# Second layer: moments, ratio and final sum on VectorE, scalings and silu on ScalarE, total on TensorE

**Trace summary.** The page is one execution under the profiler, slowest core; times in us unless marked ns, Lnnn a source line. Parts: engine busy times, 40 slices in busy tenths (PEclk is TensorE's granted clock), DMA queues, the critical chain, the costliest instruction groups (busy, mean ns, idle before and its releaser), DMA issues.

```text
span 692.5 us, 11020 instructions
## 1 busy us (share of the span) xinstructions
PE 498.2 (72%) x2877; PEld 364.2 (53%) x2878; DVE 510.9 (74%) x1025; ACT 317.0 (46%) x654; POOL 430.2 (62%) x640
## 2 busy tenths in 40 slices
PE   0036649876699999999999987566777664899910
PEld 0036644543377667667766766344444433788900
DVE  6955555783789999998999974888888896344545
ACT  4978745653346556656655644323332221233321
POOL 3033371532578888888888885777778851255644
PEclk9998889985799999999999998777877898899965
DMA  7100003001000000000000000000000001777862
GB/s 286 42 0 2 1 1 126 1 0 61 1 0 2 0 0 0 0 0 0 0 0 0 1 1 0 5 12 15 17 16 15 15 24 46 208 218 233 246 183 93
DMA packets 23180, 32.40 MB, mean 47 GB/s; under 512 B 3428, under 2 KB 14311, under 8 KB 22632
## 3 DMA queue, kind: packets, MB, share of 16 engines
q1 hardware_dynamic: 14216, 15.97, 7.0%
q10 hardware_dynamic: 6624, 11.28, 5.7%
q0 software_dynamic: 2304, 4.74, 2.0%
HBM read 24.55 MB, written 7.43 MB: 46 GB/s over the span
## 4 chain that ended last, share of the span: by engine, by line
PE 32%; DVE 30%; POOL 14%; issue 12%; DMA 4%; ACT 3%; DVEq 3%; POOLq 0%; SPq 0%; ACTq 0%
PE zbank L1022 12%; DVE arena L1454 12%; PE glbank L1135 4%; POOL x_sorted L638 3%; POOL arena L525 3%; DMA routed<-in_w_routed 3%; PE zbank L922 2%; PE zbank L924 2%; ACT arena L736 2%; PE ybank L1031 2%; DVE arena L1649 2%; PE ybank L940 1%; PE xbank L1125 1%; PE zbank L1125 1%; DVE spectra L1150 1%
## 5 line engine op out<-in xcount | busy, mean ns | idle before, releaser
L1454 DVE TENSOR_TENSOR arena<-zbank,spectra 128x384 f32<-128x384 f32 (+3 forms) x128 | 139.2, 1149 | 23.6 <-PE zbank L1022 23.6
L1022 PE MATMUL zbank<-arena,const 128*128 128x512 f32 x192 | 96.0, 638 | 15.8 <-DVE arena L1454 15.4
L1031 PEld LDWEIGHTS ybank<-const,arena 128*128 128x128 f32 x768 | 93.4, 197 | 21.4 <-DVE arena L1464 12.7
L1031 PE MATMUL ybank<-const,arena 128*128 128x128 f32 x768 | 94.0, 280 | 4.9 <-DVE arena L1464 4.9
L1022 PEld LDWEIGHTS zbank<-arena,const 128*128 128x128 f32 x192 | 35.4, 198 | 62.6 <-issue 45.3
L922 PE MATMUL zbank<-arena 128*32 128x64 f32 x128 | 22.1, 277 | 64.2 <-POOL arena L525 64.2
L791 ACT COPY glbank<-b_rows 128x1024 f32 (+1 forms) x32 | 32.5, 1017 | 75.3 <-DVE arena L1476 75.3
L525 POOL COPY arena<-arena 32x256 f32<-32x256 f32 x32 | 27.1, 846 | 61.0 <-DVE arena L1278 59.4
L659 POOL DMA_INDIRECT y_routed<-arena,ids x40 | 38.3, 959 | 42.1 <-ACT arena L899 41.8
L596 POOL TENSOR_TENSOR arena<-arena 128x768 f32<-128x768 f32 x32 | 58.1, 1817 | 9.7 <-DVE arena L1454 9.2
L1045 PE MATMUL glbank<-w_glu,arena 128*128 (+1 forms) x256 | 60.9, 381 | 0.3 <-ACT glbank L791 0.3
(11 more groups left out here) (234 smaller groups left out, 1178.6 us busy)
## 6 DMA issues: line engine op xcount, KB each, us to landing
routed<-in_w_routed ACTq DMA_DIRECT2D x42, 256.0 KB
arena<-x_sorted SPq DMA_DIRECT2D x40, 64.5 KB
routed<-in_x SPq DMA_DIRECT2D x1, 2048.0 KB, 10.2
arena<-in_x SPq DMA_DIRECT2D x1, 2048.0 KB, 7.8
arena<-y_routed SPq DMA_DIRECT2D x8, 256.0 KB, 5.0
out<-arena SPq DMA_DIRECT2D x8, 256.0 KB, 2.0
const<-in_const SPq DMA_DIRECT2D x1, 1088.0 KB, 5.0
routed<-in_w_routed SPq DMA_DIRECT2D x1, 1024.0 KB, 4.9
```

The costliest lines, as they stand in the source:

```text
L1022: mm = pe.matmul(zbank[:, m, :], fwd[m], zn[:, u, :, :], start=True, stop=True)
L1031: mm = pe.matmul(ybank[1 - u][:, c * P:(c + 1) * P], acc[:, 1 - u, m, c * H:(c + 1) * H], inv[:, m, :], start=False, stop=(c == C - 1 and ...
L1454: dve.tensor_tensor(dst.rearrange("p k (c h) -> p k c h", c=n), zbank[:, :, 0:n * H].rearrange("p k (c h) -> p k c h", c=n), sp_d.unsqueez ...
```

**Starting point.**

| stretch, us | what | PE | DVE | ACT | POOL | granted clock |
|---|---|---|---|---|---|---|
| 509 to 528 | one batch of the second layer, busy us | 12.87 | 15.90 | 5.51 | 15.16 | 0.75 |
| 547 to 566 | the batch before the last | 13.54 | 15.86 | 3.85 | 11.51 | 0.91 |
| 588 to 662 | the 40 routed tiles | 66.36 | 34.12 | 23.20 | 37.39 | 0.95 |
| 662 to 692 | tail | 0.00 | 16.29 | 5.04 | 13.72 | 0.50 |

**Reference program.**

```python
x = x + s0 * g0                       # end of layer 0
xn = layernorm(x)
# s: RWKV time mixing
xm = xn * time_mix + shift(xn) * (1 - time_mix)
k = exp(minimum(xm @ Wk.T, 60)); kv = k * (xm @ Wv.T)
wkv, wk = causal_decay_conv(kv), causal_decay_conv(k) + 1e-9
s = (sigmoid(xm @ Wr.T) * wkv / wk) @ Wo.T
# g: silu of a mixture of experts, top 1 of 8, and a shared expert
top_id, score = argmax(xn @ gate.T), sigmoid(max(xn @ gate.T))
shared = (silu(xn @ sg.T) * (xn @ su.T)) @ sd.T
routed = swiglu of expert top_id, on xn * score
x = x + s * silu(shared + routed)
```

**Modification.** GpSimd's chain of small variance steps before the power goes to VectorE as six steps; its scaled rows, and VectorE's first half of the mix, go to ScalarE, and the product L651 goes to VectorE. The minimum is taken after the exponential, in place. ScalarE also takes the bonus term of the denominator with its 1e-9, and the shared expert's gate uses `Silu` in place of `Tanh` and a second product. In the tail two TensorE products with the identity sum both parts into one PSUM bank per batch, and VectorE does the last addition. The diff, cut to its core:

```diff
+EXP_60 = float(np.exp(np.float32(60.0)))
...
+        tot_banks = [ybank[0][:, :], ybank[1][:, :], glbank[:, 0, :], glbank[:, 1, :], zbank[:, 0, :], zbank[:, 1, :],
+                     zbank[:, 2, :], xbank[:, :]]
...
+            def token_rstd(n, u):
+                pool.wait_ge(nstats, MOMENTS * (n + 1))
+                if at_least(n, 2):
+                    pool.wait_ge(xn1_ready, C * (n - 1))
+                pool.tensor_tensor(rs[:, u, 2, :], moments[:, u, 5, :], pconst[:, 0, 0, :], ALU.pow).then_inc(nrstd, 1)
+                pool.wait_ge(nrstd, NRSTD * n + 1)
+                pool.tensor_tensor(rs[:, u, 0, :], rs[:, u, 2, :], pconst[:, 3, 0, :], ALU.mult).then_inc(nrstd, 1)
+                pool.tensor_tensor(rs[:, u, 1, :], rs[:, u, 2, :], moments[:, u, 3, :], ALU.mult).then_inc(nrstd, 1)
...
-                    pool.wait_ge(xs_ready, 2 * (n - 1))
-                pool.tensor_tensor(xs[:, u, :, 0:H], xn1[:, u, :, :],
-                                   sc[:, u, 1, :].unsqueeze(2).broadcast_to([P, C, H]), ALU.mult).then_inc(xs_ready, 1)
                 pool.tensor_tensor(xs[:, u, :, H], id_f[:, ds(n * C, C)], pconst[:, 6, 0, :], ALU.mult).then_inc(xs_ready, 1)
...
                 if n + 2 < B:
-                    rstd(nstats, nrstd, n + 2, u)
+                    token_rstd(n + 2, u)
                 scatter(n, u)
                 if n + 1 < B:
                     scaled(n + 1, 1 - u)
-                pool.wait_ge(wkv_step, WKV * (n + 1))
-                pool.tensor_tensor(ratio, num, den, ALU.mult).then_inc(ratio_ready, 1)
                 if n + 3 < B:
...
-            for b in range(B):
-                pool.wait_ge(gated, b + 1)
-                pool.tensor_tensor(x1[:, b, :, :], x1[:, b, :, :], gat[:, b, :, :], ALU.add).then_inc(final_step, 1)
...
+            def scale_mix(n):
+                if at_least(n, 1):
+                    act.wait_ge(kvr_psum, n)
+                act.activation(xm, ybank[0][:, :], ACT.Identity, scale=cols[:, 4:5]).then_inc(xm_scaled, 1)
...
+            def scale_rows(n, u):
+                act.wait_ge(sc_ready, 2 * (n + 1))
+                if at_least(n, 2):
+                    act.wait_ge(scattered[u], 16 * C * (n // 2))
+                for c in range(C):
+                    act.activation(xs[:, u, c, 0:H], xn1[:, u, c, :], ACT.Identity,
+                                   scale=sc[:, u, 1, c:c + 1]).then_inc(rows_scaled, 1)
...
             def second(n, u):
-                act.wait_ge(kmin_ready, n + 1)
+                act.wait_ge(kvr_psum, n + 1)
                 if at_least(n, 1):
                     act.wait_ge(wkv_step, WKV * n)
-                act.activation(ek, kmin, ACT.Exp).then_inc(ek_ready, 1)
+                act.activation(ek, zbank[:, 0, :], ACT.Exp).then_inc(ek_ready, 1)
                 if at_least(n, 1):
                     act.wait_ge(rw_ready, n)
                 act.activation(tr, zbank[:, 2, :], ACT.Tanh, scale=0.5).then_inc(tr_ready, 1)
-
-                def gate_tanh(f):
+                act.wait_ge(wkv_step, WKV * n + 1)
+                act.activation(den, ek, ACT.Identity, scale=dcol[:, 2:3], bias=tiny[:, 0:1]).then_inc(ek_first, 1)
+
+                def gate_silu(f):
                     act.wait_ge(gu_psum, 2 * n + f + 1)
                     if f or at_least(n, 1):
-                        act.wait_ge(ffn_step, 2 * (2 * n + f))
-                    act.activation(tg, glbank[:, 0, :], ACT.Tanh, scale=0.5).then_inc(tg_ready, 1)
-                gate_tanh(0)
+                        act.wait_ge(ffn_step, 2 * n + f)
+                    act.activation(tg, glbank[:, 0, :], ACT.Silu).then_inc(tg_ready, 1)
+                gate_silu(0)
                 if at_least(n, 1):
                     take_outputs(n - 1)
                 if follows(n, 1):
                     best_tanh(n + 1, 1 - u)
                 if follows(n, 2):
                     norm1(n + 2, u)
-                gate_tanh(1)
-                if not follows(n, 1):
+                gate_silu(1)
+                if follows(n, 1):
+                    scale_rows(n + 1, 1 - u)
...
                     take_turned(n + 2, u)
+                    scale_mix(n + 2)
...
             for b in range(B):
                 act.wait_ge(tot_ready, b + 1)
-                act.activation(gat[:, b, :, :], gat[:, b, :, :], ACT.Silu).then_inc(tot_silu, 1)
+                act.activation(gat[:, b, :, :], tot_banks[b].rearrange("p (c h) -> p c h", c=C),
+                               ACT.Silu).then_inc(tot_silu, 1)
...
+            def shared_part(b):
+                pe.matmul(tot_banks[b], ident[:, :], fo[:, b, :, :], start=True, stop=False)
+
+            def routed_part(b):
+                pe.wait_ge(routed_back[b], 16)
+                pe.matmul(tot_banks[b], ident[:, :], gat[:, b, :, :], start=False, stop=True).then_inc(tot_ready, 1)
+            pe.wait_ge(hr_ready, NT)
+            for b in range(4):
+                shared_part(b)
+            pe.wait_ge(tile_copied, NT)
+            pe.wait_ge(ytok_ready, NT)
+            for b in range(4, 6):
+                shared_part(b)
+            routed_part(0)
+            shared_part(6)
+            routed_part(1)
+            shared_part(7)
+            for b in range(2, B):
+                routed_part(b)
...
+            def token_moments(n, src, u):
+                if at_least(n, 2):
+                    dve.wait_ge(nrstd, NRSTD * (n - 1))
+                for c in range(C):
+                    dve.bn_stats(stats[:, u, c, :], src[:, c, :]).then_inc(bstats, 1)
+                w = MOMENTS * n
+                m = [moments[:, u, i, :] for i in range(6)]
+                dve.wait_ge(bstats, C * (n + 1))
+                dve.tensor_tensor(m[0], stats[:, u, :, 1], stats[:, u, :, 4], ALU.add).then_inc(nstats, 1)
+                dve.tensor_tensor(m[1], stats[:, u, :, 1], stats[:, u, :, 4], ALU.subtract).then_inc(nstats, 1)
+                dve.tensor_tensor(m[2], stats[:, u, :, 2], stats[:, u, :, 5], ALU.add).then_inc(nstats, 1)
+                dve.wait_ge(nstats, w + 2)
+                dve.tensor_scalar(m[3], m[0], -0.5 * H ** 0.5, None, ALU.mult).then_inc(nstats, 1)
+                dve.scalar_tensor_tensor(out=m[4], in0=m[1], scalar=H / 4, in1=m[1], op0=ALU.mult,
+                                         op1=ALU.mult).then_inc(nstats, 1)
+                dve.wait_ge(nstats, w + 5)
+                dve.scalar_tensor_tensor(out=m[5], in0=m[2], scalar=H * EPS, in1=m[4], op0=ALU.add,
+                                         op1=ALU.add).then_inc(nstats, 1)
...
             def mix(n, u):
 
-                dve.wait_ge(xT_ready, n + 1)
-                dve.tensor_scalar(xm, xT[:, u, :], cols[:, 4:5], None, ALU.mult).then_inc(xm_step, 1)
-                dve.wait_ge(xm_step, 2 * n + 1)
+                dve.wait_ge(xm_scaled, n + 1)
                 dve.scalar_tensor_tensor(out=xm[:, 1:T], in0=xT[:, u, 0:T - 1], scalar=dcol[:, 3:4],
                                          in1=xm[:, 1:T], op0=ALU.mult, op1=ALU.add).then_inc(xm_step, 1)
...
             def second(n, u):
 
                 routing = place_tokens(n + 1, 1 - u) if follows(n, 1) else tile_tables()
-                dve.wait_ge(kvr_psum, n + 1)
-                if at_least(n, 1):
-                    dve.wait_ge(ek_ready, n)
-                dve.tensor_scalar(kmin, zbank[:, 0, :], 60.0, None, ALU.min).then_inc(kmin_ready, 1)
                 if follows(n, 1):
                     mix(n + 1, 1 - u)
                 next(routing, None)
                 if follows(n, 2):
                     dve.wait_ge(x1_step, 2 * (n + 3))
-                    norm_stats(x1[:, ds(n + 2), :, :].squeeze(1), u, nstats)
+                    token_moments(n + 2, x1[:, ds(n + 2), :, :].squeeze(1), u)
                 next(routing, None)
 
                 w = WKV * n
                 if at_least(n, 1):
                     dve.wait_ge(wkv_step, w)
                 dve.wait_ge(ek_ready, n + 1)
+                dve.tensor_scalar(ek, ek, EXP_60, None, ALU.min).then_inc(wkv_step, 1)
+                next(routing, None)
+                dve.wait_ge(wkv_step, w + 1)
                 dve.tensor_tensor(kv, ek, zbank[:, 1, :], ALU.mult).then_inc(wkv_step, 1)
-                next(routing, None)
                 step_decay = dcol[:, 1:2].broadcast_to([P, T])
                 dve.tensor_tensor_scan(s_den[:, 1:T + 1], step_decay, ek, 0.0, ALU.mult, ALU.add).then_inc(wkv_step, 1)
                 next(routing, None)
-                dve.wait_ge(wkv_step, w + 1)
+                dve.wait_ge(wkv_step, w + 2)
                 dve.tensor_tensor_scan(s_num[:, 1:T + 1], step_decay, kv, 0.0, ALU.mult, ALU.add).then_inc(wkv_step, 1)
                 next(routing, None)
 
                 def shared(f):
                     dve.wait_ge(tg_ready, 2 * n + f + 1)
-                    dve.scalar_tensor_tensor(out=sl, in0=tg, scalar=1.0, in1=glbank[:, 0, :], op0=ALU.add,
```

(86 more changed lines are left out.)

**Estimate beforehand.** VectorE (13.6 us) and a nearly as full ScalarE (13.5 us) were to bound the second layer's batch, 15.3 us with bubbles. Savings of 26 us there and 6 in the tail gave 693.2 - 32 = 661 us, range 651 to 672.

**After the run.** Change in run time: -3.3%.

The changed kernel takes 671.18 us, the median of four runs (670.33 to 675.12), against 694.55 us (693.19 to 696.29) of the kernel before on the same chips: ratio 0.967, 95% interval 0.963 to 0.972. The profiled execution took 670.33 us; its span is 668.5 us where it was 692.5.

What follows compares the result with a forecast made beforehand.

Steps and rivals of the forecast that it cites:

- 26 us in the second layer: Second layer: six batches save 3.9 us each, the last two 1.5 each, 26 us in all.
- 6 in the tail: Tail: product and addition take 1.3 us a batch after, eight batches end near 680 instead of 686.3 us; saving 6 us.
- The change takes that wait away: Second layer: VectorE's 3.07 us wait per batch for GpSimd's ratio, behind the rows and four scatters, goes.
- 13.6 us: VectorE's work in a second-layer batch after the change: 15.9 - 3.9 + 1.6 = 13.6 us, not expected to be reached.
- fall by 1.0 us: VectorE's closing product falls about 1.0 us, as GpSimd's residual no longer runs beside it (1.74 against 0.69 us).
- My start of 15.9 us: VectorE's busy time in a second-layer batch of 19.23 us before the change, from which its sum starts.
- With bubbles I take 15.3 us: Second-layer batch time after: 15.3 us, with VectorE at 13.6 us and ScalarE at 13.5 us, in one order.
- not 3.9: Second layer: each of six batches was to save 3.9 us.
- not 1.5 each: Second layer: each of the last two batches was to save 1.5 us.
- Four table loads: ScalarE, second layer: Exp, Silu, Tanh, Silu need four table loads a batch, 1.28 us each.
- not for 13.5: ScalarE's work in a second-layer batch: 5.5 + 5.1 + 2.9 us for rows, mix and denominator, 13.5 us.

**Why the prediction was right that it gets faster and a third too high on the gain.**

I forecast 661 us, 32 us less than before, of which 26 us in the second layer and 6 in the tail. Measured were 671.18 us, and by the traces 12.6 us in the second layer, 9.4 in the tail and 2.1 in the routed tiles. That this lies inside the range of 651 to 672 us is partly luck: the second layer gave less than half of its forecast, and 5.5 us that I had not forecast, in tail and tiles, made up for part of it. Without these the time would have been some 677 us, outside the range.

**The main cause of the gain in the second layer is the shortening of GpSimd's chain ahead of its scatters.** Before, GpSimd and VectorE went in a ring. Read from the trace: 4.9 us of VectorE's closing product, minimum, mix and statistics; 6.4 us of eleven small variance steps on GpSimd; 4.9 us of four scatters; 1.7 us of scores and scaled rows; and 1.3 us of ratio, on which the next closing product waits. Together they are the whole 19.2 us of a batch. Moving the variance sums to VectorE, and nothing else, took the kernel from 694.99 to 680.90 us and the batch from 19.2 to 16.84 us, of which VectorE is then busy for all but 0.1 us. The new tail alone took it from 694.46 to 683.96. The two savings make 24.6 us, a little more than the whole change has. From batch 0's reciprocal to batch 7's it took 114.5 us with the sums moved alone and 114.9 with the whole change. The other parts (ratio, scaled rows, mix, bonus term, silu) thus brought no net time on top of these two. They take work from VectorE, 16.8 us a batch with the sums moved alone against 15.2 with the whole change, but TensorE's half clock, told below, holds the batch there. That is a difference of runs: of those parts only the ratio was moved alone.

**"The change takes that wait away": true, but its bound was misread.** I put the wait of 3.07 us for the ratio down as VectorE's loss, as if moving the product removed it. With the product alone moved, the time was 688.83 us, 5.6 us less, and VectorE waited 1.26 us for GpSimd's residual in its place. With the product alone put back into the changed kernel it was 673.0 us, 1.8 us more than the changed kernel in other runs, and VectorE did not wait for it; by its trace the second layer even ended 0.9 us earlier. What counted was how late GpSimd came to the product, not who made it.

**"13.6 us" of VectorE work: too low.** VectorE is busy for 15.2 to 15.3 us of a 16.95 us batch. The closing product did not fall by 1.0 us: it takes 1.55 to 1.64 us in the first five batches, since GpSimd's residual still runs beside it (its second step from 506.32 to 507.99 where the product starts at 506.90), against 0.69 us alone. The Trainium skill, SBUF — State Buffer, section "SBUF: two separate sides", says that a VectorE instruction with two SBUF inputs and a GpSimd one that reads SBUF lock each other out for a whole instruction; 1.75 and 0.69 us for one and the same product in the tail agree. My start of 15.9 us was also 0.2 us short: it was read in a stretch of 19.0 us, and the whole batch of 19.23 us from 515.33 holds 16.1 us of VectorE's work.

**"With bubbles I take 15.3 us": this step failed most, the batch is 16.95 us.** I had looked for the bubbles between ScalarE and VectorE, and they came from TensorE. It idles for 3.67 us ahead of the small products that rank the tokens, and then the granted clock is 0.50, which is 1.2 GHz, for 5.5 us; the shared expert's gate and up products with the following key, value and receptance products take 7.2 us. With the output product made four times, so that most of the idle time is filled, the clock stayed at 1.00, the batch fell to 15.3 to 15.6 us, nearly all of it VectorE's work (5.18 of 5.20 us in one stretch), and the time to 667.87 us with more work done (the seven intervals between reciprocals together 106.3 us in place of 114.9). The Trainium skill, TensorE: Matmul & The Clock Gate, section "What's actually happening", says that the clock is set by how busy the engine has been recently; these numbers agree. The half clock was there before as well (0.50 from 522.4 to 528.6 us), but hidden, since GpSimd took longer still. From batch 0's reciprocal to batch 6's the change therefore saved 14.6 us, 2.4 each and not 3.9; what follows saved 0.7 and 0.9 us, not 1.5 each.

**"Four table loads": there are two, and they cost nothing here.** A Tanh right behind the Silu ran without a load, so the table that holds Silu here has Tanh as well. With Tanh in place of Silu, in a kernel that leaves out the silu's multiplication, the loads went away and the time was 673.42 us, no less than 671.18. The Trainium skill, ScalarE: Activation LUTs, section "What ACT_TABLE_LOAD costs", gives 1,283 ns for the load and 1,380 for a drain; the load is 1.28 us here, but it starts 0.02 us after the scaling ahead of it ends, the Exp starts 0.01 us after the load, and no drain shows between them. ScalarE is busy for 10.7 us of a batch and not for 13.5.

**The start of the layer was not in my sum.** Batch 0's reciprocal starts 3.7 us later than before. Two places show it. The last gate product of layer 0 took 3.47 us in place of 1.97; ahead of it TensorE's logits wait 1.41 us for ScalarE's new scaling, where they waited 0.73. ScalarE's first scaled rows then waited 5.0 us for GpSimd's scores, ahead of a copy whose input had been there since 438.4 us. With those rows put behind the copy and the mix, the kernel took 666.91 us: 2.1 us came at the start, and 4.8 more between the first and the last reciprocal.

**The tail gave 9.4 us, not 6.** The additions ended 16.2 us after the issue of the loads where it had been 21.8: 5.6 us, as forecast. From the end of the last addition to the end of the span it was 6.2 us before, with that addition on GpSimd, and is 2.5 us with it on VectorE. I had left that stretch unchanged. It is 6.2 us in the traces of all three kernels with the old tail and 2.5 or 2.6 in all six with the new one. The last bytes of the stores moved some 4.4 us ahead of the end before and some 0.8 us ahead of it after, so the difference stands behind the stores. What fills it wasn't tested.

**The routed tiles, which I left unchanged, are 2.1 us shorter.** The table load ahead of their first silu is gone, but the traces do not show that as the cause. In the four kernels without that load the tiles took 74.1, 74.7, 75.9 and 78.6 us, in the five with it 75.5 to 76.4. So the 2.1 us lie within what differs from kernel to kernel there, and their cause stays open.

**What to carry to other kernels.**

Where two engines wait for each other once in a loop, walk round the whole ring and sum what lies on it: shorten its longest chain of small instructions before you move the one at which the wait shows. Then look for the next ring, with its own durations. Here an idle gap on TensorE with the half clock behind it cost nothing under a slower engine, and held the batch once that engine was out of the way. And read the stretch behind the last instruction too: it was 6.2 us with the old tail and 2.5 us with the new one.

**What the hardware did that I had not expected.**

- More matmuls made the kernel faster: four output products in place of one brought 671.18 to 667.87 us, with a granted clock of 1.00 in place of 0.50 in the products behind them. In the changed kernel with ScalarE's first scaled rows put later, the same four gate and up products took 1.96 us behind 3.30 us of idle time in one batch, and 3.63 us behind 4.10 us in the next.
- Small instructions of GpSimd on 128x4 elements took mostly 0.20 us each at 421 us, in front of the layer. In the batches, beside VectorE's scans and products, four of the same steps took 1.24, 1.14, 0.71 and 0.47 us, 2.8 us more of the 6.3 us; the power takes 1.0 us in both places. The two longest end with VectorE's scans: one step at 520.39 and the scan beside it at 520.41, the next at 521.61 and its scan at 521.62. One step in front of the layer took 1.32 us, beside a VectorE product of 1.42 us, and ended 0.07 us after it. So the length of the chain came in part from what VectorE did beside it. The six that replaced them on VectorE took 0.15 to 0.17 us each in the batches.
- The first indirect scatter of a batch took 1.76 us after the change and 1.07 before; it begins earlier, beside VectorE's scan, and which of the two matters was not tested.
